# The block boundary of a blockwise scan: flag loaded early on each engine, and the next block's constants accumulated in the banks of its first sweep

### What does this kernel compute?

```python
def step(buf, q_i):                       # buf: the last 64 values, (B, 64, D)
    ki = jnp.concatenate([buf, jnp.zeros((B, 1, D))], axis=1)
    scores = jnp.einsum('bwd,d->bw', q_i[:, None, :] * ki, w2_w) + w2_b[0]
    alpha = jax.nn.softmax(scores, axis=1)
    v_i = jnp.einsum('bwd,bw->bd', ki, alpha)
    return jnp.concatenate([buf[:, 1:, :], v_i[:, None, :]], axis=1), v_i
_, vs = jax.lax.scan(step, init_buf, qs)  # T - 64 steps
v_local = jnp.concatenate([feature[:, :W, :], jnp.transpose(vs, (1, 0, 2))], axis=1)
y = jnp.tanh(v_local) * feature + feature # then layer norms, and the experts
```

### Which lines change?

- The flag: the sum into `ps_flag` comes before the scores of block n-1. Each of the three engines loads the flag as soon as it is there, before the first sweep of the next block. VectorE takes the window maximum (`prep_max`) right after that load, and passes the semaphore for it on at the start of the next block (`max_out`).
- The constants: the part known early is now accumulated straight in the banks `ps_na0` and `ps_nb0` of the next block's first sweep (`next_zero`, `next_old0_b`, `next_old0_a`), after sweep 5 of this block. The old part of block n-1 is added to it there by `first_sweep`. `Apart` with its copy and `first_const` are gone.
- Sweep 1 begins with the weighed rows of the first sweep. The constants are copied out of both banks by ScalarE and VectorE after the first weights and rows (`Asb`, now two buffers), and sweep 1 adds that copy. Before, sweep 1 added `Apart` and the product Eold[1] x R again.
- `prep_shift`, `prep_old0` and `logits` each move one sweep later. `values(.., 0)` goes behind the transpose of the coefficients; `values(.., 1)` and `turn_rows` go behind the first sweep.

The core of the diff (the rounds of extra sweeps and the declarations are left out):

```diff
@@ -640,23 +639,23 @@
                 hold(pe, "pe", turned_kept, nb)
                 key_scores(AUG_STEP, q, slot, ps_old, ps_old0n, old0_all, old0_psum)
 
-            def prep_zero(nb):
+            def next_zero(nb):
                 pe.wait_ge(zrow_ready, nb)
                 pe.wait_ge(e0_ready, nb)
                 hold(pe, "pe", zexp_ready, nb)
-                a = ps_a[:, AG:AG + AB].rearrange("p (b i) -> p b i", b=B)
+                a = ps_na0[:, 0:AB].rearrange("p (b i) -> p b i", b=B)
                 every_zero = zrow[W:AUG, W:GX + 1].unsqueeze(1).to_broadcast([B, B, G1])
                 mm(a, zexp[W:AUG, :], every_zero, stop=False)
                 mm(a[:, :, 0:S], ident, const("mask_in").rearrange("p (b i) -> p b i", b=B), start=False, stop=False)
 
-            def prep_const_a(nb, slot):
+            def next_old0_b(nb, slot):
                 pe.wait_ge(r0_ready, nb)
-                a = ps_a[:, AG:AG + AB].rearrange("p (b i) -> p b i", b=B)
-                mm(a, Eold[0][:], every(R[slot][:, W:GX + 1]), start=False)
-                mm(ps_a[:, AB:ALEN], zexp[W:AUG, :], zrow[W:AUG, :], stop=False)
-
-            def prep_const_b(slot):
-                mm(ps_a[:, AB:ALEN], Eold[0][:], R[slot][:], start=False).then_inc(const_psum, 1)
+                mm(ps_nb0[:, 0:GX + 1], zexp[W:AUG, :], zrow[W:AUG, :], stop=False)
+                mm(ps_nb0[:, 0:GX + 1], Eold[0][:], R[slot][:], start=False, stop=False)
+
+            def next_old0_a(slot):
+                mm(ps_na0[:, 0:AB].rearrange("p (b i) -> p b i", b=B), Eold[0][:], every(R[slot][:, W:GX + 1]),
+                   start=False, stop=False)
 
             def load_flag(c):
                 hold(pe, "pe", flag_ready, c)
@@ -668,13 +667,8 @@
 
             def old1_scores(nb, q, c):
 
-                pe.wait_ge(apart_ready, nb)
                 hold(pe, "pe", ct_ready, c)
                 key_scores(AUG, q, 1 - q, ps_old, ps_old1n, old1_psum, old1n_psum)
-
-            def first_const():
-                const_a(0, Apart)
-                const_b(0, Apart)
 
             def turn_coefs(p, t):
                 hold(pe, "pe", x_done, t)
@@ -692,96 +686,92 @@
                 c = checks(pe, n, extra)
                 t0 = pe.snap(extra) + (n - 2) * LATER
                 te = pe.snap(extra) + (n - 2) * LATER_E
-                slot = 1 - p
-                const_a(1, Apart)
-                const_b(1, Apart)
-                weigh_a(1, Eold[1][:], R[slot], False, False)
-                weigh_b(1, Eold[1][:], R[slot], False, False)
-                for k in range(1, FIXED):
-                    if k == 1:
-                        pe.wait_ge(x_first, c)
-                        pe.wait_ge(e_first, c)
-                        weigh_a(1, Efirst[:], Xfirst)
-                        weigh_b(1, Efirst[:], Xfirst)
-                        pe.wait_ge(a_kept, nb)
-                        pe.wait_ge(b_kept, nb)
-                    else:
-                        pe.wait_ge(x_done, t0 + k)
-                        pe.wait_ge(e_done, te + k)
-                        if k < FULL:
-                            weigh_a(k, Ein[(k + 1) % 2][:], X[(k + 1) % 2])
-                        weigh_b(k, Ein[(k + 1) % 2][:], X[(k + 1) % 2])
-                    if k + 1 < FIXED:
-                        if k + 1 < FULL:
-                            const_a(k + 1, Asb)
-                        const_b(k + 1, Asb)
-                    if k == 1 and prep:
+                pe.wait_ge(x_first, c)
+                pe.wait_ge(e_first, c)
+                weigh_a(1, Efirst[:], Xfirst, True, False)
+                pe.wait_ge(a_kept, c)
+                mm(ps_na1[:, 0:AB], ident, Asb[p][:, AG:AG + AB], start=False).then_inc(a_psum, 1)
+                weigh_b(1, Efirst[:], Xfirst, True, False)
+                pe.wait_ge(b_kept, c)
+                mm(ps_nb1[:, 0:GX + 1], ident, Asb[p][:, AB:ALEN], start=False).then_inc(b_psum, 1)
+                for k in range(2, FIXED):
+                    if k < FULL:
+                        const_a(k, Asb[p])
+                    const_b(k, Asb[p])
+                    if k == 3 and prep:
                         prep_shift(n)
-                    if k == 2 and prep:
+                    if k == 4 and prep:
                         prep_old0(n, 1 - p, 1 - p)
-                    if k == 3 and prep:
-                        prep_zero(n)
-                    if k == 4:
-                        if prep:
-                            prep_const_a(n, 1 - p)
-                        if row(n, 4):
-                            logits(n - 4)
-                    if k == 5:
-                        if prep:
-                            prep_const_b(1 - p)
-                        hold(pe, "pe", th_done, n - 1)
-                        values(n - 1, 1 - p, 0)
+                    if k == 5 and row(n, 4):
+                        logits(n - 4)
+                    pe.wait_ge(x_done, t0 + k)
+                    pe.wait_ge(e_done, te + k)
+                    if k < FULL:
+                        weigh_a(k, Ein[(k + 1) % 2][:], X[(k + 1) % 2])
+                    weigh_b(k, Ein[(k + 1) % 2][:], X[(k + 1) % 2])
 
             def next_start(n, p, prep, c):
 
+                flag_sum(c)
                 if prep:
-                    pe.wait_ge(apart_ready, n)
-                    first_const()
                     old1_scores(n, 1 - p, c + 1)
-                flag_sum(c)
+                else:
+                    hold(pe, "pe", ct_ready, c + 1)
                 if scanned(n + 2):
                     prep_window(n + 1, p)
+                load_flag(c)
+                if prep:
+                    first_sweep(p, c + 1)
 
             def scan_block(n, p):
 
                 prep = scanned(n + 1)
                 sweeps(n, p, prep)
                 c = checks(pe, n, extra)
+                if prep:
+                    next_zero(n)
+                    next_old0_b(n, 1 - p)
                 turn_coefs(p, pe.snap(extra) + (n - 1) * LATER + 1)
+                if prep:
+                    next_old0_a(1 - p)
+                hold(pe, "pe", th_done, n - 1)
+                values(n - 1, 1 - p, 0)
+                pe.reg_mov(left, PAIRS)
+                if row(n, 4):
+                    pe.wait_ge(lg_kept, n - 2)
+                next_start(n, p, prep, c)
+                values(n - 1, 1 - p, 1)
                 if row(n, 3):
                     turn_rows(n - 3)
-                next_start(n, p, prep, c)
-                values(n - 1, 1 - p, 1)
-                if prep:
-                    first_sweep(p, c + 1)
-                pe.reg_mov(left, PAIRS)
-                load_flag(c)
...
@@ -975,11 +960,12 @@
                                ps_na[k % 2][:, 0:AB].rearrange("p (b i) -> p b i", b=B)[:, :, 0:S], ACT.Exp, scale=rz
                                ).then_inc(e_done, 1)
 
-            def first_weights(c):
+            def first_weights(c, slot):
                 act.wait_ge(first_recip, c)
                 act.activation(Efirst[:].rearrange("p (b i) -> p b i", b=B),
                                ps_na0[:, 0:AB].rearrange("p (b i) -> p b i", b=B)[:, :, 0:S], ACT.Exp, scale=rz_first
                                ).then_inc(e_first, 1)
+                act.copy(Asb[slot][:, AG:AG + AB], ps_na0[:, 0:AB]).then_inc(a_kept, 1)
 
             def load_flag(c):
                 hold(act, "act", flag_ready, c)
@@ -988,8 +974,6 @@
             def scan_block(n, p):
                 prep = scanned(n + 1)
                 t0 = act.snap(extra) + (n - 2) * LATER
-                act.wait_ge(first_recip, checks(act, n, extra))
-                act.copy(Asb[:, AG:AG + AB], ps_na0[:, 0:AB]).then_inc(a_kept, 1)
                 if row(n, 4):
                     rows_out(n - 4)
                 for k in range(1, FULL):
@@ -1006,12 +990,12 @@
                             logits_out(n - 4)
                         if row(n, 3):
                             norm_x1(n - 3)
+                act.reg_mov(left, PAIRS)
                 if prep:
-                    prep_const(n)
                     old1_weights(checks(act, n, extra) + 1)
-                    first_weights(checks(act, n, extra) + 1)
-                act.reg_mov(left, PAIRS)
                 load_flag(checks(act, n, extra))
+                if prep:
+                    first_weights(checks(act, n, extra) + 1, 1 - p)
                 with act.While(lambda: act.snap(more) >= 1):
                     act.wait_ge(a_psum, act.snap(extra) + (n - 1) * LATER_E + 1)
                     weights(5)
...
@@ -1176,12 +1160,13 @@
                 v.wait_ge(old1n_psum, c)
                 v.tensor_copy(R[slot][:, W:GX], ps_old1n).then_inc(r1_ready, 1)
 
-            def first_rows(c):
+            def first_rows(c, slot):
                 v.wait_ge(first_a, c)
                 v.reciprocal(rz_first, ps_na0[:, S:S + 1]).then_inc(first_recip, 1)
                 v.wait_ge(first_recip, c)
                 v.wait_ge(first_b, c)
```

(65 more changed lines are left out.)

### What does the profiler show before the change?

The page is one execution under the profiler, slowest core; times in us unless marked ns, Lnnn a source line. Parts: engine busy times, 40 slices in busy tenths (PEclk is TensorE's granted clock), DMA queues, the critical chain, the costliest instruction groups (busy, mean ns, idle before and its releaser), DMA issues.

```text
span 2099.9 us, 39879 instructions
## 1 busy us (share of the span) xinstructions
PE 1636.2 (78%) x11971; PEld 1366.3 (65%) x11971; DVE 1053.4 (50%) x3167; ACT 647.4 (31%) x1571; POOL 738.4 (35%) x1170
## 2 busy tenths in 40 slices
PE   5589888888888888887397999999999999990000
PEld 4477777777777777775256878787878888880000
DVE  2233444444444444444694554545455445545665
ACT  2422233333333333333003443444443434430000
POOL 1122344444444444445005231313223231106876
PEclk9876999999999899998598999999999999995555
DMA  5410000000000000000001121221212121106444
GB/s 133 126 37 1 10 10 10 10 10 10 10 10 10 10 10 10 10 10 11 10 2 48 46 86 43 80 70 61 82 41 81 51 91 41 41 21 190 124 133 123
DMA packets 81657, 100.40 MB, mean 48 GB/s; under 512 B 16985, under 2 KB 71074, under 8 KB 81442
## 3 DMA queue, kind: packets, MB, share of 16 engines
q1 hardware_dynamic: 69282, 65.75, 10.0%
q0 software_dynamic: 12288, 33.57, 5.5%
HBM read 65.74 MB, written 33.56 MB: 47 GB/s over the span
## 4 chain that ended last, share of the span: by engine, by line
PE 65%; issue 13%; POOL 10%; DVE 7%; ACT 2%; DVEq 2%; DMA 1%; ACTq 0%; POOLq 0%; SPq 0%
PE bank L510 62%; POOL wbuf L488 5%; ACT h_high L1072 1%; DVE h_low L1408 1%; POOL shift_b L407 1%; POOL Dn L409 1%; PE bank L579 1%; PE bank L681 1%; DVEq L1193 1%; POOL col L405 1%; DVE w_low L1396 1%; PE bank L860 1%; ACT arena L922 1%; DVE col L1198 1%; DVE Asb L1210 1%
## 5 line engine op out<-in xcount | busy, mean ns | idle before, releaser
L510 PE MATMUL bank<-w_both,h_high 128*128 128x512 f32 x1024 | 371.4, 404 | 26.2 <-DVE h_low L1408 14.0
L1077 ACT ACTIVATE arena<-bank,b1T 128x512 f32<-128x512 f32 x256 | 176.6, 690 | 547.1 <-PE bank L510 547.1
L463 POOL DMA_INDIRECT stage<-x_rows,slot_token x128 | 138.2, 1080 | 516.7 <-PE bank L860 386.2
L1408 DVE TENSOR_TENSOR h_low<-arena,h_high 128x512 fp32r<-128x512 f32 x256 | 198.0, 785 | 233.9 <-ACT h_high L1072 233.7
L510 PE MATMUL bank<-w_both,h_low 128*128 128x256 f32 x1024 | 290.1, 283 | 0.0
L510 PEld LDWEIGHTS bank<-w_both,h_high 128*128 128x128 f32 x1024 | 195.7, 191 | 76.1 <-DVE h_low L1408 19.1
L510 PE MATMUL bank<-dT_high,w_high 128*128 128x512 f32 x512 | 200.6, 392 | 5.6 <-POOL w_both L456 3.4
L510 PE MATMUL bank<-dT_high,w_low 128*128 128x512 f32 x512 | 200.6, 392 | 0.0
L510 PE MATMUL bank<-dT_low,w_high 128*128 128x512 f32 x512 | 200.3, 391 | 0.0
L510 PEld LDWEIGHTS bank<-w_both,h_low 128*128 128x128 f32 x1024 | 197.2, 193 | 0.0
L974 ACT ACTIVATE Ein<-bank,col 128x128 f32<-128x128 f32 x260 | 95.7, 368 | 301.4 <-DVE col L1158 297.4
(11 more groups left out here) (178 smaller groups left out, 2996.3 us busy)
## 6 DMA issues: line engine op xcount, KB each, us to landing
wbuf<-in_L_ffn_w SPq DMA_DIRECT2D x16, 1024.0 KB, 8.0
expert_out<-orow SPq DMA_DIRECT2D x32, 512.0 KB, 2.9
stage<-in_L_attn_feature SPq DMA_DIRECT2D x64, 128.0 KB, 2.5
x_rows<-xs SPq DMA_DIRECT2D x16, 512.0 KB
out<-stage SPq DMA_DIRECT2D x64, 128.0 KB, 2.6
xs<-x_rows SPq DMA_DIRECT2D x8, 512.0 KB, 8.2
stage<-x_rows,slot_token POOLq DMA_INDIRECT x128, 2.8
wbuf<-expert_out,slot_get POOLq DMA_INDIRECT x128, 2.9
```

Source lines behind the costliest of these rows:

```text
L463: pool.indirect_dma_start(stage[j % 2][:, t, :], None, x1d, bass.IndirectOffsetOnAxis(ap=slot_token[:, n:n + 1], axis=0), bounds_check=NT ...
L510: return pe.matmul(o, l, r, start=start, stop=stop, **kw)
L1077: act.activation(h_raw[:, m, :], ps_h[m % len(ps_h)][:], ACT.Relu, bias=b1T[:, bass.ds(e, 1), m:m + 1].rearrange("p o m -> p (o m)")).then ...
L1408: v.tensor_tensor(h_low[:, m, :], h_raw[:, m, :], h_high[:, m, :].bitcast(F32), ALU.subtract).then_inc(h_ready, 1)
```

### How long did it take before?

| | |
|---|---|
| median of 3 runs | 2096.05 us (2094.24 to 2101.6) |
| the profiled execution | 2101.76 us, span 2099.9 us |
| TensorE busy, whole span | 1636.2 us (78%) |
| TensorE busy, 500 to 750 us (inside the scan) | 214.03 of 250 us, granted clock 0.97 |
| VectorE, ScalarE, GpSimd busy, 500 to 750 us | 120.11, 81.90, 106.11 us |
| reciprocals of sweeps 1 and on (L1158), whole span | 322, which is 5 in each of 62 blocks and 12 more |
| VectorE copies of `Ct` and flag, once for each block and round of extra sweeps | 68 |

### What happened to the run time?

The kernel now needs 1.7% more time.

The changed kernel takes 2131.86 us, median of 4 runs (2127.96 to 2134.22), against 2095.14 us before (4 runs as well, 2091.48 to 2101.6). The ratio is 1.017 with a 95% interval of 1.0139 to 1.0201: it is slower, by about 37 us. Where one of a kernel's runs lies more than 1.5% above its fastest, only the fast ones are compared.

What follows compares the result with a forecast made beforehand. The prediction took the scan to be bound by its chain of sweeps, no engine being full. Gains of 1.9 and 0.6 us less a 0.7 us loss gave 1.8 us a block, 62 times: 1985 us, range 1945 to 2045 us.

Steps and rivals of the forecast that it cites:

- the slower way that it named: Scan: full flag load, delayed boundary and copy outweigh a 1.23 us sweep gain; 0.7 us more a block, about 2139 us.
- Sweep 1 to 5: Scan sweeps: Dn wait on GpSimd goes, zero part and constant products leave; 8.12 to 6.2 us, gain 1.9 us.
- First reciprocal to that of sweep 1: Scan, before sweep 1: less idle for flag and branch, two product groups gone, a 0.27 us copy added; gain 0.6 us.
- Sweep 5 to the next first reciprocal: Block boundary: moved products before the scores, flag load before the first sweep, partly repaid; loss 0.7 us on 3.03 us.
- The sum: Three stretches of a scan block together: gain of 1.8 us a block, 62 times, 112 us.

### Why was the prediction wrong?

**The main cause.** The forecast was 1985 us, and the changed kernel took 2131.86 us. TensorE's clock fell to 1.2 GHz in nearly every block of the scan: 0.75 was granted on the mean, 0.97 to 1.00 before. The part of the change that brings this is the one for the constants: it puts products for the next block, two of them only 4 rows deep, in one stretch behind sweep 5, where TensorE has no idle time. With these two products alone run over 128 rows, zeros added, the clock stayed at 1.00 and the changed kernel took 1937.92 us instead of 2131.86 us.

In the regular blocks that is 2.88 us a block (13.64 to 10.76 us), and most of the rest of the 194 us lies in the first blocks, which have extra rounds of sweeps. About 2.0 us of the 2.88 us is the clock. The other 0.9 us is a direct saving, mainly because the products follow each other faster: the one block that the changed kernel ran at the full clock took 11.51 us, and the same kind of block 10.63 us with the wide products. Both parts are estimates from that one block. The same edit in the kernel before, at the full clock in both, saved 0.6 us a block, and the whole kernel 46 us.

**The step that failed.** The prediction took the durations of three stretches of a block from rows at the full clock and summed what each would gain or lose, with no term for the clock, though the profile before already showed 0.74 of it from 150 to 250 us. In its place the runs showed a loss of about 2.0 us a block to the half clock, more than the 1.8 us that the sum gave as a gain. Its bounds did not cover that either: the slower way that it named, 2139 us, came near in time by luck. It was built on a register load and moved products at the full clock, and the block at the full clock shows a gain and no such loss.

The three terms are judged by the block that the changed kernel ran at the full clock, beside the block of the kernel before in the same place of the scan.

**Sweep 1 to 5**, forecast to shrink from 8.12 to 6.2 us once the shift no longer waits for GpSimd: right in size. It went from 8.13 to 5.96 us.

**First reciprocal to that of sweep 1**, forecast to gain 0.6 us: right in size. It went from 2.34 to 1.68 us. The forecast started from 1.92 us, which only every fourth block of the kernel before has. Against that kind it would look like a gain of 0.24 us, but two kinds of blocks would be mixed in it.

**Sweep 5 to the next first reciprocal**, forecast to lose 0.7 us on 3.03 us: right in size. It went from 3.05 to 3.87 us, 0.82 us lost. A good part of it was the narrow products: with 128 rows the same stretch took 3.2 us.

**The sum**, 1.8 us a block: 2.0 us in that block (13.52 to 11.51 us). The mean over all kinds would be about 1.6 us, an estimate. The chain was read rightly; the clock at which it runs was not read at all.

**The parts.** With the flag part alone the kernel took 2083.71 us, 0.9963 of the time before: its blocks at the full clock were 0.5 us shorter, but the clock fell in about one of four. With the constants part alone it took 2126.46 us at a clock of 0.75. So it is the constants part that brings the loss.

**Was it idle time?** No row says so. TensorE was busy for all of the 3.0 us before the fall. The Trainium skill, TensorE: Matmul & The Clock Gate, in "What's actually happening", states that a hardware block sets the clock by how busy TensorE has been recently. The busy share in these traces alone doesn't tell when: six more full products a block at the boundary raised the clock only to 0.84, and the fastest run of that kernel took 2198.88 us.

**What stays open.** These runs do not settle why the clock falls in those stretches. They show that running two products over 128 rows instead of 4, with the number of products and of columns unchanged, was enough to keep it at 1.00 in the changed kernel. Whether the time that the wide products save, or their depth itself, keeps the clock up was not parted. Nor was it tested whether their standing together matters, as no run moved them alone. The kernel before has the same two products between its sweeps and kept the clock in its regular blocks. With the flag part alone they stay in those places, and the clock still fell in one block of four, so their standing together is at least not the only way to it.

### What carries over to other kernels?

Before summing durations for a change on TensorE, look at the granted clock of each stretch, and treat the full clock as something that a change can lose. Here the two 4-row products were the place to look, and padding them with zero rows kept the clock up and ended the loss. A chain that is 1.6 to 2.0 us shorter at the full clock was worth less than nothing here, because it was run at half clock for half of the time. When one block of a loop is read, find out whether its neighbours are alike: here one stretch took 1.92 us in every fourth block and 2.34 us in the others. Padding a product of few rows with zero rows is a cheap thing to try: it gave 2% in the kernel before and 9% in the changed one, and the change with it is 7.5% faster than the kernel before.

### What did the runs show of the hardware?

- The granted clock fell to half behind stretches in which TensorE was busy all the time by the profile (100% of 601.90 to 604.90 us), and stayed down through 100% busy stretches too.
- Four-row products between 128-row ones are slow to follow each other: pairs start 0.42, 0.42 and 0.38 us apart, against 0.31, 0.22 and 0.19 us for the same columns at 128 rows.
- In the changed kernel the half clock came back at nearly the same place, 11.3 to 12.8 us behind the first reciprocal, in 44 of 45 blocks (265 to 880 us, read in steps of 0.2 us). The whole change and its constants part alone, two kernels of different order, both took 13.64 us a block on the mean.
- More work did not keep the clock up: with six more 128x128 products a block it was granted 0.84 and 0.83, against 0.75 without them, and the kernel was 67 us slower (its fastest run against the median of the change).
